# A four-layer transformer chain on 8 cores: layer 1's products reordered, waits written in another order, two small products taken out

**Profile.** How to read it: one execution, slowest core, us unless ns; L and a number is a source line. 1 busy time by engine, 2 the same in 40 slices (tenths; PEclk the granted TensorE clock), 3 DMA queues, 4 the chain that set the end, 5 groups by cost and what they waited for, 6 DMA issues and landing times.

```text
span 61.1 us, 1408 instructions; the slowest of 8 cores (60.3 to 61.1 us)
## 1 busy us (share of the span) xinstructions
PE 56.7 (93%) x560; PEld 45.9 (75%) x560; DVE 26.9 (44%) x81; ACT 31.6 (52%) x76; POOL 9.3 (15%) x31
## 2 busy tenths in 40 slices
PE   4997999999999899999998999989999999999940
PEld 1316775998899798898984598979775598898930
DVE  0140589403682634660669920540148950122720
ACT  2692270951869605606805195197566087385400
POOL 3335002600000005557000000000120000041000
PEclk9999999999999999999999999999999999999999
DMA  0678189799999400000000000000000000000001
GB/s 0 139 63 218 73 149 214 192 276 303 286 310 318 157 0 0 11 0 5 0 0 5 0 0 0 11 0 0 0 0 0 0 0 11 0 0 0 0 0 43
DMA packets 2342, 4.25 MB, mean 70 GB/s; under 512 B 416, under 2 KB 1184, under 8 KB 2336
## 3 DMA queue, kind: packets, MB, share of 16 engines
q1 hardware_dynamic: 2160, 4.14, 26.3%
q10 hardware_dynamic: 144, 0.03, 0.2%
q0 software_dynamic: 32, 0.00, 0.0%
HBM read 4.10 MB, written 0.07 MB: 68 GB/s over the span
## 4 chain that ended last, share of the span: by engine, by line
PE 79%; DVE 7%; DMA 6%; issue 2%; ACT 1%; SPq 1%; DVEq 0%
PE psum L647 75%; DMA w<-weights 6%; PE psum L669 2%; DVE xa L500 1%; DVE k_round L524 1%; PE psum L664 1%; PE psum L675 1%; DVE bn L467 1%; DVE hT L503 1%; DVE mv L470 1%; SPq L271 1%; DVE xhat L490 1%; DVE xhat L485 1%; ACT std L397 0%; DVE x_out L642 0%
## 5 line engine op out<-in xcount | busy, mean ns | idle before, releaser
L647 PE MATMUL psum<-hT,w 128*128 128x128 f32 x54 | 8.0, 286 | 0.4 <-DVE hT L503 0.3
L533 DVE TENSOR_REDUCE neg_max<-psum 128x4 fp32r<-128x512 f32 x12 | 7.5, 684 | 0.4 <-PE psum L647 0.3
L647 PEld LDWEIGHTS psum<-hT,w 128*128 128x128 f32 x54 | 6.6, 191 | 1.3 <-DVE hT L503 0.9
L647 PEld LDWEIGHTS psum<-ident_r,neg_max 128*128 128x128 f32 x48 | 5.7, 189 | 2.3 <-DVE neg_max L533 1.5
L291 POOL TENSOR_TENSOR rstd<-base,minus_half 128x1 f32<-128x1 f32 x4 | 2.3, 564 | 27.4 <-DVE base L478 24.7
L647 PE MATMUL psum<-ident_r,neg_max 128*128 128x128 f32 x48 | 6.2, 280 | 0.0
L374 ACT ACTIVATE probsT<-psum 128x512 f32<-128x512 f32 x8 | 4.1, 602 | 3.8 <-PE psum L647 3.8
L647 PE MATMUL psum<-const-bfloat16-1.0 128*128 128x512 bf16 x10 | 4.4, 601 | 0.8 <-PEq L1053 0.8
L537 DVE TENSOR_TENSOR att<-psum,inv_sums 128x128 f32<-128x128 f32 x3 | 0.9, 292 | 8.5 <-PE psum L647 5.5
L647 PE MATMUL psum<-probsT,const 128*32 128x128 f32 x96 | 4.0, 277 | 0.0
L647 PE MATMUL psum<-cnd,w 128*128 128x128 f32 x24 | 3.8, 274 | 0.0
(11 more groups left out here) (152 smaller groups left out, 112.0 us busy)
## 6 DMA issues: line engine op xcount, KB each, us to landing
w<-weights SPq DMA_DIRECT2D x3, 512.0 KB, 8.9
w<-weights SPq DMA_DIRECT2D x3, 256.0 KB, 5.5
w<-weights SPq DMA_DIRECT2D x2, 384.0 KB, 8.5
w<-weights SPq DMA_DIRECT2D x1, 320.0 KB, 4.2
w<-weights SPq DMA_DIRECT2D x1, 192.0 KB, 4.4
const<-constants SPq DMA_DIRECT2D x1, 136.0 KB, 3.3
w<-weights SPq DMA_DIRECT2D x1, 128.0 KB, 3.9
const<-constants SPq DMA_DIRECT2D x1, 68.0 KB, 3.8
```

The costliest lines, as they stand in the source:

```text
L533: nc.vector.tensor_reduce(neg_max[:, g * NI:(g + 1) * NI], bank(g, BANK).rearrange("p (i k) -> p i k", i=NI), AX.X, ALU.max, negate=True). ...
L647: return nc.tensor.matmul(out, lhsT, rhs, start=start, stop=stop)
```

**Starting point.**

| what | before |
|---|---|
| time, median of 3 runs (range) | 62.88 us (62.75 to 64.56) |
| time of the profiled execution | 62.88 us |
| span of that execution's slowest core (all cores) | 61.1 us (60.3 to 61.1) |
| busy: PE / PE weight loads / VectorE / ScalarE / GpSimd | 93% / 75% / 44% / 52% / 15% |
| granted TensorE clock, mean by core | 0.998 to 1.000 |
| chain that ended last: PE / DVE / DMA / issue / ACT | 79% / 7% / 6% / 2% / 1% |

**Computes.**

```python
# layer 0: grouped attention with gates, then an MLP with gelu (d_ff 512)
x = x + g1 * attn(ln(x) * (1 + sc1) + sh1)
x = x + g2 * mlp(ln(x) * (1 + sc2) + sh2)

# layer 1: linear attention, 16 heads of 8
xn = layer_norm(x, norm_g, norm_b)
q = softmax((xn @ Wq + bq).reshape(B, T, H, dh), axis=-1)     # over a head's features
k = softmax((xn @ Wk + bk).reshape(B, T, H, dh), axis=1)      # over the tokens
v = (xn @ Wv + bv).reshape(B, T, H, dh)
y = einsum("bnhd,bhdl->bnhl", q, einsum("bnhd,bnhl->bhdl", k, v))
h = silu(layer_norm(y, sn_g, sn_b) * (1 + scale) + shift) @ out_W + out_b
x = x + gate_msa * h

# layer 2: attention and a gelu MLP, each behind a layer norm with scale and shift
x = x + attn(modulate(ln(x), t_emb @ wt_attn + bt_attn)) @ wo + bo
x = x + mlp(modulate(ln(x), t_emb @ wt_ffn + bt_ffn))

# layer 3: x / rms(x), scale and shift shared by both halves; masked attention; gated MLP
x = x + (softmax(mask(q @ k.T)) @ v) @ proj_w.T + proj_b      # q, k, v = (h * scale + shift) @ qkv_w.T
x = x + (silu(h1) * h2) @ mlp_w2.T + mlp_b2
```

**Change tried.** Layer 1: both halves of the condition product cond2a move up, one ahead of the turn of the centred tokens, one ahead of the root's; of the three products that start banks ahead of hT, v's column takes the place of the keys'; after hT come the two products for the maxima, the keys' column and product, the negated maxima of the keys, and only then v's product. Waits: at several places with two or more waits ahead of an instruction, their order is changed, or one of them moved elsewhere (v_ready from ahead of the first product of q_heads to ahead of the third). The norm 2m: the product of the mean with a negated identity goes, the tokens are centred on VectorE from the copy of x and turned. Layer 3: the shift's part of v was a late column multiplied by o3 into the sum; now shift times v3 is added into v's bank.

```diff
@@ gpsimd
-            pool.wait_ge(const_loaded, 16)
-            nc.gpsimd.tensor_scalar(neg_ident[:, :], ident, -1.0, None, ALU.mult).then_inc(neg_ident_made, 1)
@@ scalar, attention
                 act.wait_ge(v_done, a + 1)
                 if a == 0:
                     act.wait_ge(v_zeroed, 1)
+                if layer == 3:
+                    act.wait_ge(mask_ready, 1)
                 dst = v_pad[:, :, :, :].rearrange("p r i c -> p r (i c)")
...
-                if layer == 3:
-                    act.wait_ge(mask_ready, 1)
@@ scalar, layer 1
-            act.wait_ge(lin_done, 4)
+            act.wait_ge(lin_done, 3)
             nc.scalar.activation(exp_k[:, :], bank(2), ACT.Exp).then_inc(lin_copied, 1)
@@ vector, modulate
                 if which in SPREAD:
+                    dve.wait_ge(centred, SPREAD.index(which) + 1)
+                    scale = ...
+                    tokens, roots = (bank(b, at=at) for b, at in TURNED[which])
                     if which != "1a":
                         dve.wait_ge(mod_ready, mod_no(which))
-                    scale = ...
-                    tokens, roots = (bank(b, at=at) for b, at in TURNED[which])
-                    dve.wait_ge(centred, SPREAD.index(which) + 1)
                     nc.vector.tensor_scalar(xa[:, :], tokens, scale, None, ALU.mult).then_inc(xa_ready, 1)
-                    dve.wait_ge(xa_ready, SPREAD.index(which) + 1)
-                    dve.wait_ge(turned, norm_no(which))
+                    if which in ("2a", "2m"):
+                        dve.wait_ge(xa_ready, SPREAD.index(which) + 1)
+                        dve.wait_ge(turned, norm_no(which))
+                    else:
+                        dve.wait_ge(turned, norm_no(which))
+                        dve.wait_ge(xa_ready, SPREAD.index(which) + 1)
                     nc.vector.tensor_tensor(hT[:, :], roots, xa[:, :], ALU.mult).then_inc(hT_ready, 1)
                     return
                 dve.wait_ge(turned, norm_no(which))
+                if which == "0m":
+                    dve.wait_ge(mod_0m_ready, 1)
@@ vector, attention
-                dve.wait_ge(inv_ready, a + 1)
-                dve.wait_ge(values_done, a + 1)
+                if layer == 3:
+                    dve.wait_ge(inv_ready, a + 1)
+                    dve.wait_ge(values_done, a + 1)
+                else:
+                    dve.wait_ge(values_done, a + 1)
+                    dve.wait_ge(inv_ready, a + 1)
                 nc.vector.tensor_tensor(att[:, :], bank(1), inv_sums[:, :], ALU.mult).then_inc(att_ready, 1)
@@ vector, norm 0m
-            link(modulation("0m", 6, 3))
+            modulation("0m", 6, 3).then_inc(mod_0m_ready, 1)
             normalise("0m", x[:, :], sum_no("out", 0))
@@ vector, layer 1
-            dve.wait_ge(lin_done, 3)
+            dve.wait_ge(lin_done, 4)
             nc.vector.tensor_copy(v_lin[:, :], bank(5)).then_inc(v_lin_ready, 1)
@@ vector, norm 2m
             statistics("2m", bank(STREAM))
+            dve.wait_ge(x_ready, sum_no("out", 2))
+            centre("2m", x[:, :])
             modulate("2m")
@@ vector, end
+            dve.wait_ge(sum_done, sum_no("down", 3))
             dve.wait_ge(x_biased_ready, 1)
-            dve.wait_ge(sum_done, sum_no("down", 3))
             nc.vector.tensor_tensor(x_out[:, :], bank(STREAM), x_biased[:, :], ALU.add).then_inc(out_ready, 1)
@@ tensor, attention
-                    late_column(1, wcol("up3", FC + 3))
-                    late_column(2, wcol("v3")).then_inc(late_cols_done, 1)
+                    late_column(1, wcol("up3", FC + 3)).then_inc(late_cols_done, 1)
...
-                last = mm(bank(6), hT[:, :], wv, start=layer != 2)
+                last = mm(bank(6), hT[:, :], wv, start=layer != 2, stop=layer != 3)
...
+                elif layer == 3:
+                    last = mm(bank(6), shift_b, wv, start=False)
                 last.then_inc(v_done, 1)
...
-                pe.wait_ge(v_ready, a + 1)
                 if layer == 2:
                     pe.wait_ge(x_ready, sum_no("out", 1))
                 for g in range(NR):
+                    if g == 2:
+                        pe.wait_ge(v_ready, a + 1)
...
                 add_x("out", layer)
-                if layer == 3:
-                    mm(bank(STREAM), late_cols[:, FC:FC + 1].broadcast_to([D, T]), wcol("o3"), start=False, stop=False)
                 if layer == 0:
                     per_feature(0, "bup0", 0)
+                pe.wait_ge(att_ready, a + 1)
+                if layer == 0:
                     pe.wait_ge(w_out0_ready, 1)
-                pe.wait_ge(att_ready, a + 1)
@@ tensor, norm 2m
-                    b, at = TURNED["2m"][0]
-                    pe.wait_ge(neg_ident_made, 1)
-                    pe.wait_ge(var_ready, norm_no("2m"))
-                    mm(bank(b, at=at), mv[:, 0:1].broadcast_to([T, D]), neg_ident[:, :], stop=False)
-                    pe.wait_ge(x_ready, sum_no("out", 2))
-                    mm(bank(b, at=at), x[:, :], ident, start=False).then_inc(centred, 1)
+                    pe.wait_ge(xhat_ready, norm_no("2m"))
+                    centred_turn("2m", xhat[:, :])
                     spread_root("2m")
@@ tensor, layer 1
             condition(6, 0, "cond1", halves=(1,))
+            condition(6, 2, "cond2a", halves=(0,))
             pe.wait_ge(xhat_ready, norm_no("1a"))
             centred_turn("1a", xhat[:, :])
+            condition(6, 2, "cond2a", halves=(1,), last=True)
             spread_root("1a")
-            condition(6, 2, "cond2a", last=True)
             pe.wait_ge(lin_cols_ready, 1)
             q_col, k_col, v_col = (lin_cols[:, j:j + 1] for j in range(3))
             mm(bank(0), ident, k_col.broadcast_to([D, T]), stop=False)
             per_column(1, q_col)
-            per_column(2, k_col)
+            per_column(5, v_col)
             pe.wait_ge(hT_ready, hT_no("1a"))
             mm(bank(0), wcol("k1"), hT[:, :], start=False).then_inc(lin_done, 1)
             mm(bank(1), hT[:, :], wcol("q1"), start=False).then_inc(lin_done, 1)
+            per_column(2, k_col)
             mm(bank(2), hT[:, :], wcol("k1"), start=False, stop=False)
-            mm(bank(5), hT[:, :], wcol("v1"), stop=False)
-            per_column(5, v_col, start=False, stop=True).then_inc(lin_done, 1)
             pe.wait_ge(max_k_ready, 1)
             mm(bank(2), neg_max_k[:, :].broadcast_to([D, T]), ident_r[:, :], start=False).then_inc(lin_done, 1)
+            mm(bank(5), hT[:, :], wcol("v1"), start=False).then_inc(lin_done, 1)
             mm(bank(3), wcol("q1"), hT[:, :], stop=False)
...
             late_column(0, wcol("up3", FC + 2))
+            pe.wait_ge(hs_ready, 1)
             pe.wait_ge(w_out1_ready, 1)
-            pe.wait_ge(hs_ready, 1)
             mm(bank(STREAM), hs[:, :], w_out1[:, :], start=False).then_inc(sum_done, 1)
```

More of the change, by code:

```diff
@@ L47 @@
            ("g1", 1), ("b1", 1), ("gs1", 1), ("bs1", 1), ("g2a", 1), ("b2a", 1), ("g2m", 1), ("b2m", 1), ("g3", 1),
-           ("bcond1", 2), ("bcond2a", 2), ("bcond2m", 2), ("bcond3", 2), ("bgated3", FC), ("none", 1),
+           ("bcond1", 2), ("bcond2a", 2), ("bcond2m", 2), ("bcond3", 2), ("bgated3", FC),
            ("bgate0a", 1), ("bgate0m", 1), ("bup0", FC), ("bdown0", 1), ("bq1", 1), ("bk1", 1), ("bv1", 1), ("bo1", 1),
@@ L105, in build @@
         ident_r = sb("ident_r", [128, 128], F32R)
-        neg_ident = sb("neg_ident", [128, 128])
         x = sb("x", [T, D])
@@ L118, in build @@
         lin_cols = sb("lin_cols", [128, 3])
-        late_cols = sb("late_cols", [128, FC + 1])
+        late_cols = sb("late_cols", [128, FC])
         xa = sb("xa", [D, T])
@@ L188, in build @@
         half_made, ones_made, ident_r_made = sem("half_made"), sem("ones_made"), sem("ident_r_made")
-        neg_ident_made = sem("neg_ident_made")
         v_zeroed, eps_made = sem("v_zeroed"), sem("eps_made")
@@ L202, in build @@
         rows_done, rows_ready = sem("rows_done"), sem("rows_ready")
+        mod_0m_ready = sem("mod_0m_ready")
         x_biased_ready, out_ready, xa_ready = sem("x_biased_ready"), sem("out_ready"), sem("xa_ready")
@@ L494, in modulate @@
                 if which in SPREAD:
+                    dve.wait_ge(centred, SPREAD.index(which) + 1)
+                    scale = vcol("g1") if which == "1a" else mod_a[:, NORMS.index("3a"):NORMS.index("3a") + 1] if which == "3m" else mod_a[:, n:n + 1]
+                    tokens, roots = (bank(b, at=at) for b, at in TURNED[which])
                     if which != "1a":
                         dve.wait_ge(mod_ready, mod_no(which))
-                    scale = vcol("g1") if which == "1a" else mod_a[:, NORMS.index("3a"):NORMS.index("3a") + 1] if which == "3m" else mod_a[:, n:n + 1]
-                    tokens, roots = (bank(b, at=at) for b, at in TURNED[which])
-                    dve.wait_ge(centred, SPREAD.index(which) + 1)
```

(8 more changed lines are left out.)

**Outcome.** Run time went down by 1.6%.

| | before | after |
|---|---|---|
| time, median of 4 runs (range) | 62.81 us (62.65 to 64.56) | 61.76 us (61.68 to 61.84) |
| ratio, 95% interval | | 0.9841 (0.9814 to 0.9868) |
| span, slowest core | 61.1 us | 60.0 us |

The kernel is 1.05 us faster, 1.6%; the prediction was 61.9 us in 61.3 to 62.5. The run of 64.56 us fell in a slower state of the chip, and the ratio is taken without it.

The account below looks back on a forecast made before the run. Bound: the chain of waits, 79% on TensorE in short stages, so what ends each stage's wait counts. Waits 0.5, layer 1 0.4, detours 0.05 - 0.05 and a little from v_ready: 1.0 us faster, 61.9 us, range 61.3 to 62.5.

Parts of the forecast that it names:

- The price of a wait: Ahead of chain stages: a wait ending last and written last costs about 0.07 us that one written first seems to avoid.
- The sum of the waits: Reordered waits on the chain: 0.5 us in all, plus perhaps 0.05 us a layer from the moved v_ready.
- eight places: Norm 0m, attention sums of layers 0 and 2, layer 0's output product, hs, 2a, 3m, x_out: about 0.06 us each.
- the moved wait for v: v_ready in the attention's q_heads: may give 0.05 us a layer.
- Layer 1: New product order: hT's products about 0.25 us sooner, keys' maxima another 0.2, product with v_lin about 0.4 in all.
- Layer 3's detour: Late column's removal gives at most 0.05 us; shift times v3 adds 0.22 us TensorE work before scores; 0.05 us lost.
- Centring 2m on VectorE: At norm 2m: costs about what the copy's product cost and spares a wait, 0.05 us gained.
- The way to slower: New wait order costs 0.07 us at some ten places, added product delays scores: 63.2 us; slower by over 2%, chance 0.04.

**Why the prediction was right in its time, and where terms were off.**

**The main cause is where the waits stand: which one is written first, and ahead of which instruction.** With the changes to waits alone the kernel took 62.0 us where it had taken 62.92 (ratio 0.987), 0.73 us by the traces' stages (distances between the same two instructions, medians over the cores, from layer 0's att to the output). With layer 1's order of products alone it took 62.48 us (0.9941), 0.40 us by the stages; with the two detours alone (the mean product of norm 2m, the late column of layer 3) 62.76 us (0.9983), nothing that can be measured. All together took 61.76 against 62.81 us, 0.93 us by the stages. The rest of the 1.05 us lies ahead of them: 0.02 us in layer 0's attention, where a pair of waits changed places, and otherwise in a start that differs by as much between profiled runs of unchanged code, so nothing is read from it.

The forecast of 1.0 us hit the total with some luck: the waits gave 0.73 us where about 0.6 was forecast, and two other terms fell short by 0.07 and 0.14 us, as told below.

**The price of a wait was right.** The prediction read 0.02 us of VectorE's sequencer and 0.05 us more ahead of xa (the product of the turned tokens and the scale) and took 0.07 us as what a wait costs that ends last and is written last. Six waits that were long met, added to the kernel before ahead of the wait that ended last, made the kernel 0.46 us slower by the stages and 1.0% by the times; the same six written behind it made no difference (0.01 us). So it is the place and not the number: the wait written first stood on the instruction itself, the others were instructions ahead of it. At the kernel's last addition, x_out, the chain before was

```profile
58.73 0.03 issue
58.76 0.02 DVEq L641
58.78 0.04 issue
58.83 0.29 DVE x_out L642
```

It waited for its sum in an instruction of its own and then for the long met x_biased on the addition; after the change it was the other way round, and the gap fell from 0.10 to 0.03 us. The Trainium skill, "Perfetto Trace Analysis", section "Identifying Dependency Chains", says that an instruction with waits on several engines may have "EventSemaphore instructions inserted prior to the instruction with additional wait conditions"; this case's traces agree, with the 0.02 us piece of the sequencer.

**The sum of the waits was too small, by places that it left out.** It was put at 0.5 us for eight places and 0.05 us a layer for the moved wait for v; the waits alone gave 0.73 us. The eight places gave 0.43 us, 0.02 of it ahead of the stages: 0.06 or 0.07 at five of them, but 0.05 and 0.02 at the attention sums of layers 2 and 0, and 0.04 at norm 2a, where hT did not come forward as far as xa. Norms 3a and 2m gave 0.06 and 0.07 us more. The largest part that was missing is layer 3's attention, 0.16 us from k_round (the keys as VectorE copies them for the first scores) to the logarithm of the sums: 0.06 us at the wait for the mask ahead of the exponentials, which was not counted, and 0.10 us that is put down to the moved wait for v, which no run moved alone. In layer 2 that moved wait brought the plain scores forward by 0.17 us, the idle time ahead of them falling from 0.40 to 0.24 us, and yet gave only 0.03 us in the end, because the maxima on VectorE (four of 0.62 us) did not move with it: from their start to the logarithm of the sums it was 4.53 us before (33.01 to 37.54) and 4.49 us after (32.23 to 36.72), so they paced the stretch.

**Layer 1 was right in its total, and slightly reduced in company.** Forecast were 0.25 us up to the products of hT (the normalised, turned tokens), 0.2 us more at the keys' maxima, and no more than 0.4 us at the product with v_lin, as v's copy and cnd (columns of the modulation, also on VectorE) would end last. Alone it gave 0.38 us up to hT's products and 0.40 us at that product. The first step was put too low: the two halves of cond2a were four passes of about 0.11 us between the turn of the root and hT's products, and before the change TensorE came to these products 0.43 us behind the end of hT; with the four passes gone it waits for hT and follows it by 0.06 us. The 0.22 us at the maxima were nearly all lost to cnd, as forecast. In the changed kernel layer 1 gave 0.33 us. The new order of waits is the wrong one at the hT of norm 1a: the wait for the turned root is written first there, xa ends last, and the gap between xa and hT is 0.10 us instead of 0.03. Before, hT had 0.4 us to spare and the place was not on the chain, so with the waits alone the same 0.10 us cost nothing; now TensorE waits for it. A kernel with that one order turned back was not run.

**Layer 3's detour was mis-sized.** The prediction took 0.05 us lost for the product of shift and v3 ahead of the scores, as TensorE had idled 0.32 us there. That 0.32 us is the idle time of the weight-load row. TensorE's matmuls had none: ahead of the scores of 46.77 the kernel before shows

```profile
46.47 0.38 PE L647 MATMUL psum<-mask_diag,const-bfloat16-1.0 128*128 128x512 bf16 x1
```

and the scores' load comes 0.30 to 0.31 us behind the start of this mask product in both kernels (46.47 and 46.77 before, 45.65 and 45.96 after). So the 0.22 us of the added product delayed the scores in full, from 0.09 to 0.31 us behind k_round. The second thing missed is who waits for the scores: the maxima, which pace the attention once the plain scores come early. Put back into the changed kernel, the late column gave 0.21 us up to att (the attention's result on VectorE) and cost 0.03 us behind it, 0.19 us by the stages over the whole kernel (61.71 against 61.76 us, which the times alone can't tell apart). Without the changes to waits the same detours cost only 0.07 us up to att: the maxima had 0.16 us to spare there, as it took 4.88 us from their start to the logarithm and takes 4.71 us where they pace it. This is also why the parts do not add up: 0.73, 0.40 and 0.01 us make 1.14, not 0.93; 0.15 of the difference is in the stretch up to layer 3's att and 0.09 ahead of layer 1's first product of hT.

**Centring 2m on VectorE** was forecast as worth 0.05 us with the wait spared. By the stages the change of order gives 0.07 there, the detour alone 0.03 and both 0.11 us: right in sign, a little more in size.

**The way to slower did not happen, except in its smaller half.** It said that the new order might cost 0.07 us at some ten places, with the added product delaying the scores. The scores were delayed, by 0.22 us; but the changes to waits alone made the kernel 1.3% faster.

**What to carry to other kernels.**

Where an instruction waits for several semaphores, let the one that ends last be the one on the instruction itself (here: written first); the sequencer's short pieces in the chain of waits show the places, and they have to be looked for again after every other change. Moving a product into idle time is free only while nothing behind it is paced by what it delays, and idle time of the weight-load row is TensorE's only where its matmul row is idle too. In a chain of short stages, compare the distance between the same two instructions over all cores: it settled differences of 0.05 us that the times could not.

**What the runs showed of the hardware.**

- On VectorE, from the release to the work it took 0.09 us where the wait that ended last was an instruction of its own (0.02 us in the sequencer, 0.04 to 0.05 us until the work starts) and 0.02 us where it was on the instruction. TensorE gained 0.06 us at each of two places by the new order (layer 0's output product, the product of hs), ScalarE 0.06 us at layer 3's first exponential. Six waits that were long met, written behind the one that ended last, made no difference together (0.01 us).
- With the six long met waits written first, the stage with 2a's statistics was 0.20 us longer instead of 0.07: behind the statistics of 2a the chain shows 0.16 us of issue ahead of the next VectorE instruction where it is otherwise 0.02. The runs don't explain it.
- Centring 128x128 float32 with one column operand took 0.29 us from SBUF and 0.35 us from PSUM, on VectorE.
